# A fused graph-attention and graph-convolution kernel: another order of work in its front on ScalarE, VectorE and TensorE

### What does this kernel compute?

```python
# x: 2048 x 512 f32; adj: 2048 x 2048 f32 of zeros and ones; H = 16 heads of 32
seq = (x @ W_seq).reshape(N, H, DH)
score1 = einsum('nhd,d->hn', seq, a1); score2 = einsum('nhd,d->hn', seq, a2)
scores = leaky_relu(score1[:, :, None] + score2[:, None, :], 0.2)
attn = softmax(scores + (1 - adj)[None] * -65500.0, axis=-1)
hidden = einsum('hij,jhd->ihd', attn, seq).reshape(N, 512) @ W_out + b_out
x = layernorm(x + elu(hidden))
S = (adj + adj.T) * 0.5 + eye(N); dinv = deg(S) ** -0.5   # deg: the row sums of S
x = layernorm(x + (1e-8 * ones(N, N)) @ (dinv[:, None] * S * dinv[None, :]) @ x)
# the second layer is called with (x, adj, adj): adj also stands where 1e-8 * ones does in the signature
```

### What was edited?

ScalarE takes several `near` ahead of the `seq_out` that it took behind each before, and the comparisons of head 0 are now behind the last `near`, six in place of eight (VectorE has ten in place of eight). TensorE has projections 6 and 7 ahead of the first row sums, and each `add_rows` and `turns` further back; the projection of tile 15 is whole and stands ahead of the last row sums. VectorE takes four comparisons first and then parts of S; the copy of S's late part is split in two waits; `empties` and `filled` run for all four column groups before the four `first_cut`.

```diff
--- before.py
+++ after.py
@@ -16,7 +16,7 @@
 IW = CH // IPB
 NACT = 11
 NDVE = NB - NACT
-NACT0 = 8
+NACT0 = 6
 NDVE0 = NB - NACT0
 LOW = 2.0 ** 11
 VLOW = 2.0 ** 7
@@ -387,10 +387,6 @@
                 act.wait_ge(group_done, H * NG + g + 1)
                 act.activation(Rl[:, blocks, :], sums(k, 2)[:, blocks, :], ACT.Copy, scale=1.0 / VLOW).then_inc(low_ok, 1)
 
-            def both(b):
-                near(b)
-                seq_out(b + 2)
-
             for b in range(3):
                 near(b)
             act.wait_ge(abrow_mm, 4)
@@ -398,25 +394,37 @@
             for b in range(FIRST):
                 seq_out(b)
             near(3)
-            both(4)
+            near(4)
+            seq_out(6)
+            near(5)
+            seq_out(7)
+            near(6)
             act.wait_ge(e_in, 1)
             act.activation(vv[:, 0, :, :], bcol[:, :, :], ACT.Exp).then_inc(e_ok, 1)
             act.activation(vv[:, 1, :, :], bcol[:, :, :], ACT.Exp, scale=ALPHA).then_inc(e_ok, 1)
             act.activation(up[:, :, :], Wt[:, :, 0, 0:H], ACT.Exp, scale=ALPHA - 1.0).then_inc(e_ok, 1)
-            for b in range(5, 9):
-                both(b)
-            act.wait_ge(rows_in[0], 16)
-            for b in range(9, 13):
-                compare(1, b - 9, 0)
-                both(b)
+            seq_out(8)
+            near(7)
+            near(8)
+            seq_out(9)
+            near(9)
+            seq_out(10)
+            near(10)
+            seq_out(11)
+            near(11)
+            near(12)
+            seq_out(12)
             near(13)
-            compare(1, 4, 0)
+            seq_out(13)
             near(14)
             near(15)
+            seq_out(14)
+            act.wait_ge(rows_in[0], 16)
+            compare(1, 0, 0)
+            seq_out(15)
             act.wait_ge(sums_mm, 4)
             act.activation(sums16, pb[SUM_BANK][:, :], ACT.Copy).then_inc(sums_ok, 1)
-            seq_out(15)
-            for t in range(5, NACT0):
+            for t in range(1, NACT0):
                 compare(1, t, 0)
             act.wait_ge(near_ok, NB)
 
@@ -590,37 +598,29 @@
             for kind, sign in ((0, 1.0), (1, -1.0)):
                 dve.tensor_scalar(vv[:, kind, :, :], vv[:, kind, :, :], sign * VSCALE * VLOW, None,
                                   ALU.mult).then_inc(scal_ok, 1)
-            s_outs(4, 12)
             dve.wait_ge(rows_in[0], 16)
-            whole_rows(0, 2)
-            s_outs(12, 16)
-            whole_rows(2, 4)
+            whole_rows(0, 4)
+            s_outs(4, 8)
+            whole_rows(4, 6)
+            s_outs(8, 16)
+            whole_rows(6, NDVE0)
             s_outs(16, 24)
-            whole_rows(4, 6)
-            s_outs(24, 32)
-            whole_rows(6, NDVE0)
-            s_outs(32, NU)
-            dve.wait_ge(near_ok, NB)
+            dve.wait_ge(near_ok, KEPT)
             late = adjT[:, 0:KEPT, 3 * CH:].bitcast(u32)
             dve.tensor_tensor(S8[:, 0:KEPT, 3 * CH:].bitcast(u32), late, late, ALU.bitwise_and).then_inc(kept_ok, 1)
+            s_outs(24, NU)
+            dve.wait_ge(near_ok, NB)
             late = adjT[:, KEPT:, :].bitcast(u32)
             dve.tensor_tensor(S8[:, KEPT:, :].bitcast(u32), late, late, ALU.bitwise_and).then_inc(kept_ok, 1)
             dve.wait_ge(s_ok, NU)
             dve.wait_ge(kept_ok, 2)
-            empties(0)
-            filled(0)
-            empties(1)
-            filled(1)
+            for c in range(NG):
+                empties(c)
+                filled(c)
             dve.wait_ge(act_masked, NACT0)
             dve.wait_ge(dve_cmp, NDVE0)
-            first_cut(0)
-            empties(2)
-            filled(2)
-            first_cut(1)
-            empties(3)
-            filled(3)
-            first_cut(2)
-            first_cut(3)
+            for c in range(NG):
+                first_cut(c)
             dve.sem_inc(masked, NB - NG)
             dve.wait_ge(deg_mm, 1)
             row_sums = pb[AB_BANK][:, 0:NB].rearrange("p (m c) -> p c m", m=4)
@@ -927,41 +927,41 @@
                                      start=(k == 0), stop=(k == KB - 1))
                     if k == KB - 1:
                         last.then_inc(abrow_mm, 1)
+            project(6, 0, 2)
             pe.wait_ge(consts, 8)
-            add_rows(0, 3)
             pe.wait_ge(abrow_ok, 1)
             for m in range(4):
                 last = pe.matmul(pb[AB_BANK][:, m * P:(m + 1) * P], abrow[:, m * P:(m + 1) * P], ident[:, :],
                                  start=True, stop=True)
             last.then_inc(ab_mm, 1)
-            project(6, 0, KB)
+            project(6, 2, KB)
             pe.wait_ge(ab_ok, 2)
             pe.wait_ge(bmax_p, 1)
             pe.transpose(pb[AB_BANK][0:H, 0:P], bmaxp[:, :], ident[:, :]).then_inc(top_turned, 1)
-            add_rows(3, 4)
-            turns(0, 4)
-            project(7, 0, KB)
+            project(7, 0, 2)
             pe.wait_ge(top_ok, 2)
             pe.matmul(pb[AB_BANK][:, P:P + H], ones16[:, :], top[:, 1:1 + H], start=True, stop=True).then_inc(top_mm, 1)
-            add_rows(4, 6)
+            project(7, 2, KB)
+            add_rows(0, 4)
+            turns(0, 4)
             project(8, 0, KB)
             project(9, 0, KB)
-            add_rows(6, 8)
+            add_rows(4, 7)
+            project(10, 0, KB)
+            add_rows(7, 8)
             turns(4, 8)
-            project(10, 0, KB)
+            project(11, 0, KB)
             turns(8, 16)
-            add_rows(8, 10)
-            project(11, 0, KB)
             project(12, 0, KB)
-            add_rows(10, 12)
+            add_rows(8, 11)
+            project(13, 0, KB)
+            add_rows(11, 12)
             turns(16, 24)
-            project(13, 0, KB)
-            turns(24, 32)
+            project(14, 0, KB)
+            turns(24, NU)
             add_rows(12, 13)
-            project(14, 0, KB)
-            turns(32, NU)
+            project(15, 0, KB)
             add_rows(13, NB)
-            project(15, 0, 2)
             pe.wait_ge(sums_ok, 1)
             pe.wait_ge(s_ok, NU)
             for c in range(4):
@@ -971,7 +971,6 @@
                 last = pe.matmul(pb[AB_BANK][:, 4 * m:4 * m + 4], sums16[:, m * P:(m + 1) * P], pick[:, :, 0],
                                  start=(m == 0), stop=(m == 3), skip_group_check=True)
             last.then_inc(deg_mm, 1)
-            project(15, 2, KB)
             pe.wait_ge(seq_ok, NB)
 
             def gate(bank, clear):
```

### Where does the old version spend its time?

The page is one execution under the profiler, slowest core; times in us unless marked ns, Lnnn a source line. Parts: engine busy times, 40 slices in busy tenths (PEclk is TensorE's granted clock), DMA queues, the critical chain, the costliest instruction groups (busy, mean ns, idle before and its releaser), DMA issues.

```text
span 831.9 us, 30196 instructions
## 1 busy us (share of the span) xinstructions
PE 766.6 (92%) x14102; PEld 562.2 (68%) x14102; DVE 557.6 (67%) x811; ACT 447.2 (54%) x360; POOL 73.1 (9%) x142
## 2 busy tenths in 40 slices
PE   7976634999999999999999999999989999999997
PEld 3433314999999999999999999844434444444443
DVE  3225769699998989888899995279962222154443
ACT  0646467189888889887899884045531111010000
POOL 3042131000000000000000000023310000011111
PEclk9989966999999999999999999999999999999999
DMA  8874011101111110111101101012200000011111
GB/s 300 351 278 169 23 51 52 54 8 50 55 54 54 54 45 14 54 54 54 56 4 54 54 5 67 28 50 58 58 12 1 0 1 1 1 38 39 39 39 50
DMA packets 13146, 50.57 MB, mean 61 GB/s; under 512 B 1568, under 2 KB 1568, under 8 KB 8928
## 3 DMA queue, kind: packets, MB, share of 16 engines
q1 hardware_dynamic: 13024, 48.67, 16.3%
HBM read 44.34 MB, written 4.33 MB: 58 GB/s over the span
## 4 chain that ended last, share of the span: by engine, by line
PE 82%; DVE 9%; ACT 5%; issue 2%; DMA 1%; SPq 0%; POOL 0%; POOLq 0%; DVEq 0%
PE pb L1087 25%; PE pb L1022 16%; PE pb L1039 15%; PE pb L1037 15%; PE pb L885 6%; ACT adjT L367 2%; ACT big L377 2%; PE pb L1057 2%; DVE seq L811 1%; DVE stats L786 1%; DVE rows L798 1%; DVE rows L782 1%; DVE rows L796 1%; DMA seq<-in_x_turned 1%; DVE big L583 1%
## 5 line engine op out<-in xcount | busy, mean ns | idle before, releaser
L377 ACT ACTIVATE big<-rows,negb 128x2048 int8<-128x2048 f32 x173 | 329.5, 1990 | 0.0
L1037 PE MATMUL pb<-vals,big 128*128 128x66 f16 x4096 | 256.4, 192 | 0.8 <-issue 0.8
L1039 PE MATMUL pb<-vals,big 128*128 128x66 f16 x4096 | 256.5, 193 | 0.0
L1039 PEld LDWEIGHTS pb<-vals,big 128*128 128x128 fp8e5 x4096 | 253.5, 96 | 0.9 <-issue 0.9
L1037 PEld LDWEIGHTS pb<-vals,big 128*128 128x128 fp8e4 x4096 | 253.8, 97 | 0.0
L554 DVE TENSOR_TENSOR big<-big,adjT 128x512 uint32<-128x512 uint32 x240 | 151.8, 684 | 0.8 <-ACT big L377 0.8
L1022 PE MATMUL pb<-vals,adjT 128*128 128x66 f16 x4096 | 134.9, 196 | 5.5 <-issue 5.5
L1022 PEld LDWEIGHTS pb<-vals,adjT 128*128 128x128 fp8e4 x4096 | 132.4, 99 | 6.4 <-issue 6.4
L1087 PE MATMUL pb<-big,S 128*128 128x512 f16 x512 | 112.5, 383 | 2.7 <-ACT big L462 2.7
L1087 PE MATMUL pb<-big,adjT 128*128 128x512 f16 x512 | 110.7, 379 | 0.0
L549 DVE TENSOR_SCALAR big<-rows,negb 128x2048 uint8<-128x2048 f32 x83 | 105.9, 1280 | 0.0
(11 more groups left out here) (113 smaller groups left out, 556.4 us busy)
## 6 DMA issues: line engine op xcount, KB each, us to landing
big<-in_adj_turned SPq DMA_DIRECT2D x16, 1024.0 KB, 7.6
rows<-a_rows SPq DMA_DIRECT2D x16, 1024.0 KB, 4.8
vals<-in_x SPq DMA_DIRECT2D x16, 256.0 KB, 2.6
out<-vals SPq DMA_DIRECT2D x16, 256.0 KB, 2.0
seq<-in_x_turned SPq DMA_DIRECT2D x3, 1024.0 KB, 12.2
rows<-in_L_gnn_W_seq SPq DMA_DIRECT2D x4, 256.0 KB, 4.6
big<-in_L_gnn_W_out SPq DMA_DIRECT2D x1, 1024.0 KB, 5.1
seq<-in_x_turned SPq DMA_DIRECT2D x2, 256.0 KB, 5.0
```

Source lines behind the costliest of these rows:

```text
L377: act.activation(masks[:, slot, t, :].bitcast(i8), rows[:, 1 - slot, :], ACT.Sign, bias=negb[:, t, bass.ds(h, 1)], scale=-1.0).then_inc(ac ...
L1037: pe.matmul(bank[:, i * IW:i * IW + VC], mask.bitcast(fp8), vals[:, k, jb, 0:VC], start=False, stop=False, skip_group_check=True)
L1039: last = pe.matmul(bank[:, i * IW:i * IW + VC], mask.bitcast(fp8w), vals[:, k, jb, VC:GC], start=False, stop=(jb == NB - 1), skip_group_ch ...
```

### How fast was the old version?

| what | before |
|---|---|
| median of three runs | 830.2 us |
| the profiled execution's own time, and its span | 834.03 us, 831.9 us |
| TensorE busy, share of the span | 766.6 us, 92% |
| VectorE busy | 557.6 us, 67% |
| ScalarE busy | 447.2 us, 54% |
| mean granted TensorE clock, share of full | 0.971 |
| first matmul of head 0 | 135.76 us from the start of the span |

### What did the forecast say?

Lists waiting on each other in turn were taken to bound the front; row sums at 96 us plus about 22.5 us put head 0 near 118.5 us, 17 us earlier, giving 813 us, range 807 to 821.

### What happened to the run time?

Run time went down by 2.7%.

The changed kernel takes 806.88 us (median of 4 runs, 804.53 to 810.06), before 830.0 us (4 runs, 828.27 to 831.13): ratio 0.9726, 95% interval 0.9686 to 0.9765. The profiled execution took 805.91 us, its span is 804.1 us.

What follows compares the result with a forecast made beforehand.

Steps and rivals of the forecast that it cites:

- no engine was full in the front and lists that wait in turn bounded it: Front, until VectorE releases head 0 at 135.76 us: no engine is full, and lists waiting on each other in turn bound it.
- ScalarE stood 8.24 us while TensorE stood as well: Front before: ScalarE waits 8.24 us at an eviction while TensorE stands in row sums wanting a byte tile not yet made.
- an earlier start of head 0 shifts all that follows: Behind the front: TensorE is nearly always busy, so head 0 starting near 118.5 us, 17 us earlier, shifts everything behind it.
- 22.5 us are left from the copy of the row sums to head 0: End of the front: the stretch from row-sum copy to head 0 falls from 27.25 us to about 22.5 us.
- The 2.81 us wait for comparisons: Between row-sum copy and head 0: the 2.81 us wait for ScalarE's comparisons goes.
- the row sums would be ready at 96 us: TensorE's front: row sums ready near 94 us in place of 108.5, taken as 96 with slowed projections.
- projections 6 and 7 end: Start of TensorE's new list: projections 6 and 7 end near 42 us.
- the eight projections: TensorE after projections 6 and 7: eight projections at 3.65 us each make 29 us.
- two slowed projections: TensorE's front: two projections at the slowed 5.40 us would add 3.5 us, so 96 us was taken in place of 94.
- the waits for the parts of S: TensorE's transposes in the front: waits for VectorE's parts of S, 0.61 us each, make about 16 us.
- row sums and the first transposes of each group: TensorE's front: row sums and the first transposes of each group take some 6 us.
- The strongest way to a slower kernel: TensorE, waiting in short pieces, gets the lower clock all front: eight projections cost 29 us more, 842 us; slower, chance 0.04.

### Why was the prediction right, and which term was too large?

The main cause of the measured gain is that a ring of waits between ScalarE's and TensorE's lists was opened. Before, ScalarE made a byte tile and then waited for a projection; TensorE did that projection only behind the row sums of that tile and transposes; and the next row sums wanted a byte tile that ScalarE made only after it had evicted the projection. So each engine stood while the other worked. One round of before shows it, from the timelines of ScalarE (L367 makes a byte tile) and of TensorE (L894 is the row sums; the bracket is the wait and who ended it):

```profile
...
78.27 1.90 ACT L367 ACTIVATE adjT<-big 128x2048 fp8e4<-128x2048 f32 x1
...
90.90 1.90 ACT L367 ACTIVATE adjT<-big 128x2048 fp8e4<-128x2048 f32 x1
...
```

```profile
...
80.32 1.04 PE L894 MATMUL pb<-adjT,ones 128*32 128x512 fp8e4 x8 [5.30 <-ACT adjT L367]
...
106.91 1.47 PE L894 MATMUL pb<-adjT,ones 128*32 128x512 fp8e4 x12 [7.35 <-ACT adjT L367]
...
```

Byte tile 11 is made at 80.17 us, and the row sums that waited 5.30 us for it start at 80.32. ScalarE then waits 8.24 us, until 88.51 us, for projection 13, while TensorE does these row sums, eight parts of S's transposes and that projection; byte tile 12 starts only at 90.90 us, behind the eviction and a comparison. From 33 to 140 us TensorE waited 19.0 us for byte tiles in this way; in the changed kernel it does not wait for one. With both old lists put back, the other changes kept, head 0 starts 21.2 us later than in the changed kernel; with ScalarE's old list alone 4.3 us later, with TensorE's alone 0.3 us earlier. Beside VectorE's new list, either of the two new lists alone brings most of the gain: with ScalarE's old list the kernel took 811.7 us, with TensorE's 807.13, with both 827.05, before 833.22 on the same chip.

- That no engine was full in the front and lists that wait in turn bounded it: right. In the changed kernel TensorE is busy 20.0 and 18.4 us in the two stretches from 40 to 80 us, where it was busy 15.65 and 13.04 us. One reading behind it was wrong: that ScalarE stood 8.24 us while TensorE stood as well, in row sums that wanted a byte tile. In those 8.24 us TensorE worked nearly throughout; the two engines waited in turn and not together.
- That an earlier start of head 0 shifts all that follows: right. Head 0 starts 23.5 us earlier (112.22 us against 135.76), and the medians differ by 23.1 us. The kernels with one list put back, on one chip, agree: ScalarE's against TensorE's is 4.7 us at head 0 and 4.6 us in the time, VectorE's against ScalarE's 1.1 and 1.0 us.
- That 22.5 us are left from the copy of the row sums to head 0: right, 22.29 us. The 2.81 us wait for comparisons is gone, and the fill products (they spread the row sums, and VectorE marks the empty rows from them) follow the copy at once, as projection 15 now stands whole ahead of it. It needs VectorE's new order: with VectorE's old list alone put back this stretch is 26.93 us and head 0 comes 5.4 us later, since parts and copies of S then stand in front of the fills.
- That the row sums would be ready at 96 us: too late by 6.1 us, and this is nearly the whole of the error of the time (813 us forecast, 806.88 measured, a tenth of a us under the range of 807 to 821). The steps by which it was summed: projections 6 and 7 end at 42.33 us (forecast 42); the eight projections take 28.5 us from start to start of what follows (29); row sums, transposes and the waits for VectorE's parts take 19.1 us (22, which was 6 and 16); these steps made 93 and were put at "near 94"; and the 2 us added for two slowed projections did not come, as none of the eight took over 3.70 us.
- The term mis-sized most is the waits for the parts of S: 16 us at 0.61 us each is 26 parts that wait, and 14 of the 36 do. Each group of transposes runs its first four parts, and a fifth where VectorE has a bank free by then, without such a wait, since four banks are free; only the rest step at 0.60 us. The transposes from 60.78 to 64.26, 72.56 to 75.83 and 79.32 to 85.00 us are 12.4 us in all, and the parts that wait are some 8 us of it. The other term, row sums and the first transposes of each group, was too small: some 11 us in place of 6. That these two came to 22 against a measured 19.1 is luck, as 5 of the 8 us of the one error were made good by the other.
- The strongest way to a slower kernel, the lower clock for the whole front, did not come about. The granted clock was 1.00 (2.4 GHz) from 40 to 80 us and 0.83 from 80 to 100, where TensorE has nothing to do from 91.7 us on; before, it was 0.83 from 40 to 60, 1.00 from 60 to 80 and 0.83 from 80 to 100 us. Part of the gain came by way of the clock: before, two projections behind a wait of 4.34 us took 9.04 us in place of 7.02, and the one at 93.27 us took 5.23 in place of 3.49, from start to start. With a group of transposes and three row sums that were slow too, the same work took some 6 us longer than in the changed kernel. This is an estimate from the timelines; no kernel here separates it from the waits.

What the kernels do not settle: how the 18.6 us of the earlier row sums divide. With both old lists the comparisons between the byte tiles account for 9.2 us and the pairing of byte tile and eviction, with TensorE's old list, for the other 9.5; with one old list alone put back both together shrink to 4.3 us or nothing, so they are not amounts that can be added. Nor was the share of the comparisons, six on ScalarE in place of eight, put back by itself; with VectorE's new list it is 2.4 us at head 0 while both other lists are old.

### What carries over to other kernels?

When two engines each wait for the other for long, several times over, and neither is full, draw their lists side by side and follow the waits around: if each engine's next item wants the other's, which stands behind the item that is waited for now, the order may be the bound. Here it was, and moving work ahead on one of the two engines was enough. Undoing one list at a time hides such a cause (4.3 us and nothing); undoing both shows it (21.2 us). An operation put into a gap of such a ring is not free: five comparisons of 1.99 us between ScalarE's tiles cost 9.2 us there, while with the ring open, in a kernel that lost 4.3 us in all, nearly all of it ahead of the first of them, they cost next to nothing. When summing such a front, count as waits only those steps that wait for a buffer (14 of 36 here), and give the other steps their own time.

### What did the runs show of the hardware?

VectorE's comparisons now fall on GpSimd's work, and GpSimd is held up under them. In the changed kernel one GpSimd operation on 128x132 elements takes 2.48 us where the same line takes 0.54 us four microseconds later (GpSimd's timeline):

```profile
...
59.25 2.48 POOL L320 TENSOR_SCALAR vals<-Wt 128x132 f16<-128x132 f32 x1
...
63.43 0.54 POOL L320 TENSOR_SCALAR vals<-Wt 128x132 f16<-128x132 f32 x1
...
```

The long one ends at 61.73 us, just behind two comparisons of VectorE; the short one runs while VectorE adds parts of S out of PSUM and is not held (VectorE's timeline):

```profile
...
59.06 2.51 DVE L557 TENSOR_SCALAR big<-rows,negb 128x2048 uint8<-128x2048 f32 x2
61.49 4.86 DVE L553 TENSOR_TENSOR S<-pb,adjT 128x512 fp8e4<-128x512 f32 x8
...
```

GpSimd's busy time grew from 73.1 to 83.6 us, mostly by operations stretched in this way, off the path that ends the front: its last value is made at 97.85 us, head 0 starts at 112.22. The Trainium skill, SBUF — State Buffer, section "SBUF: two separate sides", says that VectorE and GpSimd share a pair of ports as an exclusive lock, held for a whole instruction, when VectorE's operation runs in a two-port mode, or has two inputs in SBUF while GpSimd's reads SBUF. The trace agrees that GpSimd is blocked, with 2.48 us under the comparisons and 0.54 us under the additions out of PSUM; in which mode the comparisons ran it does not show, and the 2.48 us end behind the second of two comparisons and not behind the first.
